# Decoder layer on one core: interleaved operand slots at the front, stores moved behind the first row writes, and folding matmuls in pairs of row halves

## The diff under test

Slot n of the queries, keys and relative keys takes partitions n, n + 6, n + 12 and so on instead of 16 adjacent ones. The SyncE queue loads step 0's keys in two halves, with a row write behind each, and issues the queries of steps 1 and 2 and the stores 8 to 15 (groups 2 and 3) behind step 0's rows and bias reads. GpSimd computes the lowest bf16 parts in VectorE's place, and issues the value tables and the second half of the padding after all of them. The first half of a group's values is projected between its queries and its keys, and copies and statistics of the next group are taken earlier. The folding units run in pairs of opposite row halves, their matmuls alternating, and the "u" units use four banks instead of two.

```diff
-SLOT_RUNS = ((0, 3), (3, 5), (5, 6))
-STACK = len(Q_SLOTS) * HD
+SLOTS = len(Q_SLOTS)
+STACK = SLOTS * HD
...
+        def unit_bank(n):
+
+            if XKV <= n < XU:
+                return (S_BANK + 2, T_BANK)[(n - XKV) // 2 % 2] + n % 2
+            return S_BANK + 2 + n % 2
...
-                eng.dma_start(q6[n * HD:(n + 1) * HD, st % 3, :, :], src[:, :, b * SEQ + i * P:b * SEQ + (i + 1) * P]
+                eng.dma_start(q6[n:STACK:SLOTS, st % 3, :, :], src[:, :, b * SEQ + i * P:b * SEQ + (i + 1) * P]
...
-                eng.dma_start(k6[n * HD:(n + 1) * HD, :, at:at + k1 - k0], src[:, :, k0:k1]).then_inc(s_k[part], 16)
+                eng.dma_start(k6[n:STACK:SLOTS, :, at:at + k1 - k0], src[:, :, k0:k1]).then_inc(s_k[part], 16)
...
-            for n0, n1 in SLOT_RUNS:
-                sp.dma_start(p6[n0 * HD:n1 * HD, :], pparts.ap()[0:n1 - n0].rearrange("t d j -> (t d) j")).then_inc(s_p6, 16)
+            for n, term in enumerate(K_SLOTS):
+                sp.dma_start(p6[n:STACK:SLOTS, :], pparts.ap()[term]).then_inc(s_p6, 16)
             for u in range(2, 8):
                 store_parts(u)
             for u in (0, 1, 4, 5):
                 sp.wait_ge(s_parts[u], 16)
             load_q(sp, 0)
-            store_parts(8)
             for u in (2, 3, 6, 7):
                 sp.wait_ge(s_parts[u], 16)
-            load_k(sp, 0)
-            store_parts(9)
-            load_q(sp, 1)
-            store_parts(10)
+            load_k(sp, 0, 0, 3)
             write_rel(0, 0)
-            store_parts(11)
+            load_k(sp, 0, 3, 6)
             write_rel(0, 1)
-            store_parts(12)
             write_rel(0, 2)
             sp.wait_ge(s_pad[0], 32)
             read_bias(0, 0)
-            store_parts(13)
             write_rel(0, 3)
             for c in range(1, QUADS):
                 read_bias(0, c)
+            load_q(sp, 1)
             load_q(sp, 2)
-            for u in range(14, 16):
+            for u in range(8, 16):
                 store_parts(u)
             sp.wait_ge(s_pad[1], 16)
...
+            def lowest(u):
+
+                pool.wait_ge(s_mid, u + 1)
+                nc.gpsimd.tensor_tensor(parts[:, u % PARTS, 2, :], rest[:, u % 2, :], parts[:, u % PARTS, 1, :], ALU.subtract
+                                        ).then_inc(s_lo, 1)
+
             deviation(0)
             pool.wait_ge(s_set, 2)
             pad_half(0)
             pool.dma_start(rel.ap()[0:1, P - 1:P], border[0:1, 1, 0:1]).then_inc(s_pad[0], 16)
-            deviation(1)
+            for g in range(GROUPS):
+                if g + 1 < GROUPS:
+                    deviation(g + 1)
+                for u in range(4 * g, 4 * g + 4):
+                    lowest(u)
             pool.wait_ge(s_pvd, 32)
             for blk in range(PV_BLOCKS):
 
                 pool.dma_start(pvt[:, blk, :], bass.AP(tensor=pvrows, offset=blk * P * HD, ap=[[HD, P], [1, P * HD]])
                                ).then_inc(s_pvt, 16)
-            deviation(2)
             pad_half(1)
-            deviation(3)
...
-            for g in range(GROUPS):
+            def copy_h(g):
+
                 act.wait_ge(s_t[1], g + 1)
                 if g >= 2:
 
                     act.wait_ge(s_v, 2 * (g - 1))
                 nc.scalar.copy(hT[:, g % 2, 1, :], ps[:, T_BANK + 1, :]).then_inc(s_tc[1], 1)
+
+            copy_h(0)
+            for g in range(GROUPS):
                 if g == 0:
                     act.wait_ge(s_cst, 64)
                 for j in range(5):
...
                         nc.scalar.copy(pk_parts[:, 1, :], pk_r[:, :]).then_inc(s_pkp, 1)
                     for pair in REL_AT.get((g, j), ()):
                         rel_copy(0, pair)
+                    if j == 3 and g + 1 < GROUPS:
+                        copy_h(g + 1)
...
+            for n in range(XU, XU + 2):
+                copy_unit(n)
             act.wait_ge(s_on, TILES + 1)
             for g in range(GROUPS + 2):
                 if g < GROUPS:
...
                     act.wait_ge(s_h2t[1], g - 1)
                     nc.scalar.copy(h2T[:, 1, (g - 2) * BANK:(g - 1) * BANK], ps[:, 1, :]).then_inc(s_h2tc[1], 1)
                 if g < GROUPS:
-                    for n in g_units(g):
+                    for n in range(XU + 2 * (g + 1), min(XU + 2 * (g + 2), XUNITS)):
                         copy_unit(n)
+                    if g == GROUPS - 1:
+                        for n in range(XU + 2 * (g + 2), XUNITS):
+                            copy_unit(n)
...
+            statistics(0)
+            normalise(0)
+            copy_h(0)
...
+            for g in range(GROUPS):
+                if g + 1 < GROUPS:
+                    statistics(g + 1)
+                take_rest(4 * g)
                 if g + 1 < GROUPS:
                     normalise(g + 1)
...
+                take_rest(4 * g + 1)
+                if g == 0:
+                    dve.wait_ge(s_pkp, 1)
+                    nc.vector.tensor_tensor(pk_r[:, :], pk_d[:, :], pk_parts[:, 0, :], ALU.subtract
+                                            ).then_inc(s_pkp, 1)
+                take_rest(4 * g + 2)
+                take_values(g, 0)
+                if g == 0:
+                    dve.wait_ge(s_pkp, 3)
+                    nc.vector.tensor_tensor(pk_parts[:, 2, :], pk_r[:, :], pk_parts[:, 1, :], ALU.subtract
+                                            ).then_inc(s_pkp, 1)
+                take_rest(4 * g + 3)
+                if g + 1 < GROUPS:
+                    copy_h(g + 1)
+                take_values(g, 1)
...
+            def fold_pair(n):
+
                 if n == XKV:
 
                     pe.wait_ge(s_xo, 16)
-                    for k in range(2):
-                        pe.wait_ge(s_xwc[k], XKV // 2)
                 if n == XU:
                     pe.wait_ge(s_xq, 16)
-                bank = S_BANK + 2 + n % 2
-                if what[0] in "kv":
-                    for m in range(what[1], what[2]):
-                        at = (m - what[1]) * CK
-                        for kc in range(2):
-                            mm = pe.matmul(ps[:, bank, at:at + CK], context_weights(what[0], kc, m), context(kc),
-                                           start=(kc == 0), stop=(kc == 1))
-                elif what[0] == "g":
-                    _, kc, hs = what
-                    for at, h in enumerate(hs):
+
+                free = XKV if n < XKV + 4 else n - 2 if n < XU else n
+                for k in range(2):
+                    pe.wait_ge(s_xwc[k], free // 2)
+                for at in range(len(units[n][2])):
+                    for n_ in (n, n + 1):
+                        what, part, hs = units[n_]
+                        h, bank = hs[at], unit_bank(n_)
                         rows = slice(XD * (h % 2), XD * (h % 2) + XD)
-                        mm = pe.matmul(ps[:, bank, at * CK:(at + 1) * CK],
-                                       xq_w[rows, h // 2, kc * P:(kc + 1) * P], xkT[rows, h // 2, :],
-                                       start=True, stop=True)
-                else:
-                    _, b_, hs = what
-                    for at, h in enumerate(hs):
-                        rows = slice(XD * (h % 2), XD * (h % 2) + XD)
-                        mm = pe.matmul(ps[0:NCTX, bank, at * D:(at + 1) * D],
-                                       xvT[rows, h // 2, b_ * NCTX:(b_ + 1) * NCTX], xo_w[rows, h // 2, :],
-                                       start=True, stop=True)
-                mm.then_inc(s_xw, 1)
+                        if what == "g":
+                            mm = pe.matmul(ps[:, bank, at * CK:(at + 1) * CK],
+                                           xq_w[rows, h // 2, part * P:(part + 1) * P], xkT[rows, h // 2, :],
+                                           start=True, stop=True)
+                        else:
+                            mm = pe.matmul(ps[0:NCTX, bank, at * D:(at + 1) * D],
+                                           xvT[rows, h // 2, part * NCTX:(part + 1) * NCTX], xo_w[rows, h // 2, :],
+                                           start=True, stop=True)
+                        if at == len(hs) - 1:
+                            mm.then_inc(s_xw, 1)
...
+            def project(g, j):
+
+                if 4 * g + j >= 2:
+                    pe.wait_ge(s_full, 4 * g + j - 1)
+                w = (wq_sb, wk_sb)[j // 2]
+                for kc in range(KC):
+                    mm = pe.matmul(ps[:, S_BANK + j % 2, :], w[:, kc, (j % 2) * P:(j % 2 + 1) * P],
+                                   hT[:, g % 2, kc, :], start=(kc == 0), stop=(kc == KC - 1))
+                mm.then_inc(s_proj, 1)
+                for pair in REL_AT.get((g, j), ()):
+                    rel_scores(0, pair)
+
+            def project_values(g, half_g):
+
+                if g >= 1:
+                    pe.wait_ge(s_vc, 2 * (g - 1) + half_g + 1)
+                for s in range(2):
+                    for kc in range(KC):
```

(146 more changed lines are left out.)

## What the kernel has to compute

```python
x = x + _L0_attn_ref(_layernorm(x), Wq, Wk, Wv, Wo, pek, pev)        # 16 heads of 16, dist clipped to +-256
#   scores = (Q K^T + Q . pek[idx]) / SCALE, causal, softmax; out = attn V + attn . pev[idx]; out @ Wo.T
x = x + _L0_xattn_ref(_layernorm(x), ctx_768, Wq, Wk, Wv, Wo, bo)    # 16 heads of 64, 77 keys
x = x + _L0_ffn_ref(_layernorm(x), wg, W, b)                         # top-1 of 8 experts, 256 tokens each
```

## Baseline

| what | us |
|---|---|
| median of 3 runs (851.19 to 853.49) | 852.1 |
| the profiled execution's own time | 852.16 |
| its span | 850.3 |
| busy in the span: TensorE, VectorE, ScalarE, GpSimd | 717.5, 566.9, 475.4, 219.0 |
| TensorE busy from 13 to 43 us, 43 to 62 us, 62 to 86 us | 25.75, 15.83, 0.83 |
| granted TensorE clock in these stretches, as a share | 1.00, 1.00, 0.60 |
| GB/s moved in these stretches | 276, 159, 171 |

### Its profile

One profiled execution on the slowest core, in us unless ns is written; L12 is line 12 of the kernel. 1 busy time (PEld: TensorE's weight loads), 2 busy tenths in 40 slices (PEclk: granted clock), 3 DMA queues, 4 the chain that ended last, 5 costly groups with the idle time before them and its releaser, 6 DMA issues.

```text
span 850.3 us, 20072 instructions
## 1 busy us (share of the span) xinstructions
PE 717.5 (84%) x7718; PEld 519.4 (61%) x7718; DVE 566.9 (67%) x1537; ACT 475.4 (56%) x1283; POOL 219.0 (26%) x317
## 2 busy tenths in 40 slices
PE   4870798798997999888989999989969999999744
PEld 2540466476665666665667676775846777777534
DVE  4750596786775788767688888734655677777533
ACT  2650587686675767766677776633225555555311
POOL 2100013114024444544321312100330021122235
PEclk9995799999999999999999999999989999999968
DMA  7889844747469668995594462484326011000061
GB/s 249 291 160 167 282 108 127 222 148 216 151 197 232 195 198 253 204 312 160 161 277 154 141 199 64 109 253 155 92 109 238 13 38 38 24 32 34 30 233 41
DMA packets 111469, 134.06 MB, mean 158 GB/s; under 512 B 12732, under 2 KB 100957, under 8 KB 110736
## 3 DMA queue, kind: packets, MB, share of 16 engines
q1 hardware_dynamic: 104400, 114.41, 45.8%
q0 software_dynamic: 6976, 18.39, 8.0%
HBM read 78.11 MB, written 57.14 MB: 159 GB/s over the span
## 4 chain that ended last, share of the span: by engine, by line
PE 60%; DVE 7%; DMA 7%; ACT 6%; issue 5%; POOL 2%; SPq 0%; POOLq 0%; DVEq 0%; ACTq 0%
PE ps L1559 10%; PE ps L1758 8%; PE ps L1721 8%; PE ps L1580 8%; PE ps L1597 6%; PE ps L1548 4%; DMA bias<-rel 4%; ACT prob L903 3%; PE ps L1449 2%; PE ps L1737 2%; PE ps L1610 2%; PE ps L1695 2%; DMA xin<-slots 2%; DVE far L1122 1%; DMA rel<-rel_out 1%
## 5 line engine op out<-in xcount | busy, mean ns | idle before, releaser
L903 ACT ACTIVATE prob<-ps,low 128x1024 f32<-128x1024 f32 (+7 forms) x256 | 190.9, 756 | 24.7 <-DVE low L1126 24.2
L1559 PE MATMUL ps<-idf,prob 128*128 128x128 f32 x1152 | 176.1, 281 | 6.6 <-DVE pT L1138 3.7
L1559 PEld LDWEIGHTS ps<-idf,prob 128*128 128x128 f32 x1152 | 130.3, 143 | 34.6 <-issue 19.1
L917 ACT COPY bandT<-ps 128x384 f32<-128x384 f32 (+3 forms) x192 | 91.8, 478 | 99.1 <-PE ps L1559 97.8
L1548 PE MATMUL ps<-k,q 96*128 96x512 bf16 (+3 forms) x384 | 105.3, 332 | 19.8 <-ACT prob L903 17.5
L729 POOL TENSOR_SCALAR_AFFINE_SELECT bandT<-bandT 128x512 f32<-128x512 f32 x48 | 30.5, 636 | 342.9 <-PE ps L1580 342.9
L1126 DVE CUSTOM_DVE_ANT_0 ps<-ps,bias,far 128x384 f32<-128x384 f32 x160 | 100.1, 626 | 5.7
L1122 DVE TENSOR_REDUCE far<-ps 128x1 f32<-128x640 f32 (+4 forms) x160 | 88.3, 552 | 21.8 <-PE ps L1548 13.6
L987 ACT ACTIVATE xp<-ps,xlow 128x77 f32<-128x77 f32 x256 | 78.8, 362 | 32.6 <-DVE xlow L1267 32.6
L1138 DVE COPY pT<-ps 128x512 f32<-128x512 f32 (+3 forms) x132 | 72.3, 547 | 35.2 <-PE ps L1559 34.2
L855 ACT COPY rel_out<-ps 128x512 f32<-128x512 f32 (+1 forms) x128 | 71.9, 565 | 31.1 <-DMA rel<-rel_out 26.5
(11 more groups left out here) (160 smaller groups left out, 1073.9 us busy)
## 6 DMA issues: line engine op xcount, KB each, us to landing
bias<-rel SPq DMA_DIRECT2D x48, 768.0 KB, 6.0
rel<-rel_out SPq DMA_DIRECT2D x56, 512.0 KB, 4.2
q<-qparts POOLq DMA_DIRECT2D x78, 64.0 KB, 4.5
slots<-blank SPq DMA_DIRECT2D x1, 4112.0 KB, 14.1
rel<-border POOLq DMA_DIRECT2D x2, 2048.0 KB, 9.3
bias<-rel SPq DMA_DIRECT2D x8, 512.0 KB, 5.0
qparts<-parts SPq DMA_DIRECT2D x8, 384.0 KB, 4.0
kparts<-parts SPq DMA_DIRECT2D x8, 384.0 KB, 5.8
```

Of the source, the lines that this page charges most:

```text
L903: nc.scalar.activation(probs_of(n, 0, (i + 1) * P), score(n), ACT.Exp, bias=low[:, h % 4:h % 4 + 1], scale=-1.0).then_inc(s_exp, 1)
L917: ins = nc.scalar.copy(to, ps[:, T_BANK + bank, (a - k0) * P:(z - k0) * P].rearrange("p (k n) -> p k n", n=P))
L1559: mm = pe.transpose(ps[:, T_BANK + bank, (kb - k0) * P:(kb - k0 + 1) * P], probs_of(n, kb * P, (kb + 1) * P), idf[:, :])
```

## Measured

Faster: a run takes 4.2% less time than it did.

The changed kernel takes 817.14 us (median of 4 runs, 814.15 to 820.38) against 852.8 us: a ratio of 0.9584, with a 95% interval of 0.9542 to 0.9625.

A forecast was written before the change was run, and what follows sets the result against it. The prediction took the kernel, where the change acts first, to be waiting for transfers. From 852.1 us it took off 18 for row-write waits, 3 for group order and 6 for the fold, and added 4 for moved transfers: 829 us, range 816 to 842.

The forecast's parts named there:

- way to the slower side: Steps 0 and 1: interleaved slots land no faster, moved stores, padding and tables delay bias by 30 us, about 855 us.
- term for the front: Up to step 0: 18 us saved on row-write waits, 3 by the order inside groups, 4 charged for moved transfers.
- the wait on the row writes: Before the first scores, ScalarE waited 23.77 us for a write of step 0's rows; about 18 us should go.
- the order of the engines' work inside the groups: Front, 13 to 43 us: new order inside groups and lowest parts on GpSimd give 3 us on busy TensorE.
- what moves behind: Eight stores, padding and value tables share transfers with bias reads; step 0, about 40 us, covers most; 4 us charged.
- the count of places where the slots act: Front only: interleaved key slots land in half of 17.6 us; no term for slot loads in later steps.
- The fold's term: Folding units: pairing saves 2 us, as many again later, two more banks remove copy waits; 6 us on TensorE's chain.

## Afterwards

### Why the prediction was right, and where its sum was not

The prediction was 829 us, the changed kernel takes 817.14 us (852.8 before).

**The main cause is the interleaving of the slots.** With only the destinations of the query, key and relative-key slots interleaved, the kernel took 833.68 us against 853.8: 20 of the 36 us. In its trace 8.5 us of that are there when step 3's values are folded (at the start of step 5), and 8.6 more come by the folding of step 9's. With adjacent slots put back into the changed kernel it took 840.06 us (four runs, 829.08 to 845.4; the quickest is the one with a trace). A stretch of loads into 16 adjacent partitions moved 113 GB/s while all DMA engines showed as busy; with every sixth partition it moved 212 GB/s, with the engines just as busy.

By the Trainium skill (SBUF — State Buffer, section "Door 1: The DMA port swizzle") a transfer's rate goes by how many of the 16 ports of SBUF, the on-chip memory that the slots lie in, its partitions reach, 27.2 GB/s for each. An estimate from that page: 16 adjacent partitions reach 4 ports, 109 GB/s, and the measured 113 is close to it. At a stride of six, 16 partitions reach 13 or 14 ports by the Trainium skill's formula, which by the same estimate would be 354 to 381 GB/s, and the measured 212 is far below. An estimate that fits both, but is not the rule of the Trainium skill: the transfer lasts as long as its busiest port, which at the stride of six takes two of the 16 partitions, and that allows 218 GB/s. Only these two layouts were run, so that the place of the slots matters is shown, and why it does is not.

**The prediction blamed the right thing, and halved the landing too easily.** It put the slow slots down to their adjacent partitions and said that interleaved ones would land in half the time. In the changed kernel they do, 8.4 us instead of 17.6, but not by the interleaving alone: with the slots alone interleaved a key slot took 11.5 us, and with adjacent slots in the changed kernel 13.4. The new order of the queue, with three key slots at a time, did the rest. The prediction's way to the slower side, that interleaved slots land no faster, is out by the same numbers.

**Its term for the front was right only as a sum, and that is luck.** It had 18 us for the wait on the row writes, 3 for the order of the engines' work inside the groups, and charged 4 for what moves behind: 17 net. In the traces the first scores start 28.2 us earlier, and 11.2 us of that are given back until step 0's values are folded, at the start of step 2: 17.0 net. The parts were not those.

The new order inside the groups was credited with 3 us because TensorE was busy for 25.75 us of 30. With that order undone, the changed kernel's first scores started 3.9 us later, but step 0's values were folded no later, and the time was 817.7 us: it is worth nothing, since step 0 then waits for the same transfers.

The cost of what moves behind was sized at 4 us, because step 0 was thought to last 40 us and to cover most of it. In the trace of the kernel before, step 0 lasts 34 us from the exponentials of its first head to those of step 1's. And after the change TensorE waited 8.02 us for step 1's queries, and the same 638 matmuls from the first scores to the folding of step 0's values were busy for 51.93 us instead of 47.38, at a mean granted clock of 0.85 instead of 0.97. With the value tables and the padding issued 42 us earlier the wait for step 1's queries was gone, but one of 8.12 us for step 0's queries stood in its place, and the time was 817.74 us. That trace was 3.4 us ahead up to the cross-attention and lost it in the last 60 us, so a small worth of the earlier place is not ruled out.

**The step that failed is the count of places where the slots act.** The prediction let them act in the front alone. The keys of the second batch are loaded in the same slots in later steps, and there the slow loads had held up the bias reads: pieces of 12.10 and 13.12 us in the chain of waits before, one of 8.63 us after. From the folding of step 3's values to that of step 9's the kernel before took 168.8 us, the changed one 159.5, the kernel with only the slots interleaved 160.2, and the changed kernel with adjacent slots 169.1. The kernels with adjacent slots all have two bias reads of 9.76 to 13.12 us in the chain there, those with interleaved slots one of about 9 us or none. These 9 us of the slots were in no term of the sum, and are most of the 12 that it missed; with them the time came out 1 us inside the lower end of the range of 816 to 842.

**The order of the SyncE queue is worth 8 to 9 us.** Alone, in the kernel before, it took the time from 853.8 to 844.7 us. On top of the interleaved slots, together with the engines' order in the groups, it gave 8.0 us (833.68 to 825.7, both with folding units issued one by one). The engines' order was worth nothing when undone, so the 8 us are put down to the queue; the old order of the queue was not put back into the changed kernel.

**The fold's term was right in mechanism and too small.** 6 us were forecast, all on TensorE's chain, from folding units that cost as much alone as a pair of opposite row halves (1.01 and 1.03 us) and from copy waits of 0.60 us. With the units and banks as before the changed kernel took 825.7 us, so it is 8.5 us. Between the folding of step 14's values and the cross-attention's first scores the traces of the kernel before and the changed one show 7.4 us: 3.8 before the output projection, and 3.6 in it, where the chain left TensorE for VectorE and GpSimd (569.54 to 594.80 us after). How they divide between pairing and banks stays open.

20 for the slots, 8 for the queue and 8.5 for the fold give the 36 measured, but they must: each is the difference to the next kernel on one way from before to after. Taken the other way round, the slots cost 23 us when undone in the changed kernel (11 in its quickest run) and the queue gave 9 alone, so each share is known to some 3 us at best.

### What to carry to other kernels

When the DMA engines show as busy and the GB/s are low, look at which partitions the transfers write before at their order: here the place in SBUF was worth 20 us and the order 8. Then find every transfer of the same shape in the whole kernel, also those in stages that look hidden, and price them all. And in a stage bound by transfers, look for where a wait goes before counting it as gained: here, transfers issued earlier and engine work taken off the path shifted the waits and left the measured time as it was.

### What had not been expected of the hardware

Loads into 16 of 128 partitions at a stride of six ran at 212 GB/s, nearly twice the 113 GB/s of 16 adjacent ones, with the same packets of about 2 KB and the DMA engines as busy. And slow slot loads of one queue lengthened reads of another: while GpSimd's queue loaded keys into adjacent partitions, bias reads on SyncE's queue stood for 12.10 and 13.12 us in the chain, where the median one of that stretch landed in 5.8 us.
